# Angles from single rows, masks converted on ScalarE, and two blocks masked on TensorE, in a rotate-attend-feed-forward kernel

## The diff under test

The timestep and the two angles are loaded as single rows on one partition, and a TensorE product with a column of ones spreads them over the 128 partitions; the constants have a semaphore of their own. ScalarE rotates batch 0 (cosines) ahead of the silu. ScalarE converts the masks to addends: batch 0 in one piece before the deviations, the rest in three pieces of two tiles between the casts of the projections and one of six tiles after them. VectorE does all sine parts of the rotation (GpSimd and ScalarE did those of batches 2 and 3), those of batch 1 between the splits of the projections. For the first two blocks (16 units) of batch 0, TensorE adds the masks of all four head rows, so GpSimd has no work before the fifth load of the ring.

```diff
+FIRST_ON_PE = 2
-        t_int = sb("t_int", [P, B], I32)
+        t_int = sb("t_int", [1, B], I32)
+        row = sb("row", [1, 3 * B])
+        ones = sb("ones", [1, P])
+        def on_pe(b, u):
+            blk, j, q = unit(u)
+            return j == ON_PE or (b == 0 and blk < FIRST_ON_PE)
# SyncE
-            sp.dma_start(cst[:, :], const).then_inc(angles_in, 16)
+            sp.dma_start(t_int[0:1, :], timestep.rearrange("(o b) -> o b", o=1)).then_inc(angles_in, 16)
+            sp.dma_start(cst[:, :], const).then_inc(const_in, 16)
# GpSimd
                 for h in range(2):
-                    if 2 * (c % 2) + h != ON_PE:
+                    if not on_pe(b, 4 * c + 2 * h):
                         mask_bias(b, c, h)
-            def masks(i, lo, hi):
-                pool.wait_ge(mask_in[i], 16)
-                pool.tensor_scalar(mask_add[:, lo:hi, :], mask_raw[:, lo:hi, :], MASKED, None, ALU.mult).then_inc(mask_done, 1)
-            def rotate(b):
-                pool.wait_ge(cos_part, 2 * b + 2)
-                pool.wait_ge(sin_part, 4 * (b - 1))
-                dst = X[:, NT * b:NT * b + NT, :]
-                pool.tensor_tensor(dst, dst, rotation[:, b - 2, :, :], ALU.add).then_inc(pool_rotated, 1)
-            masks(0, 0, NT)
             pool.wait_ge(mask_done, 1)
             for c in range(2):
                 mask_load(0, c)
-            masks(1, NT, TILES)
-            for b in range(2, B):
-                rotate(b)
# ScalarE
-            act.dma_start(t_int[:, :], timestep.rearrange("(o b) -> o b", o=1).broadcast_to([P, B])).then_inc(angles_in, 16)
-            for src, at in ((theta, COS_T), (phi, COS_P)):
-                act.dma_start(angle[:, at:at + 2 * B].rearrange("p (r b) -> p r b", r=2),
-                              src.rearrange("(o r b) -> o r b", o=1, r=1).broadcast_to([P, 2, B])).then_inc(angles_in, 16)
+            for src, at in ((theta, B), (phi, 2 * B)):
+                act.dma_start(row[0:1, at:at + B], src.rearrange("(o b) -> o b", o=1)).then_inc(angles_in, 16)
             act.activation(sincos[:, :], angle[:, :], ACT.Sin).then_inc(sin_done, 1)
-            act.wait_ge(sin_done, 1)
-            act.activation(emb[:, :], sincos[:, SIN_E:COS_E + B], ACT.Silu).then_inc(silu_done, 1)
-            def sines(b): ...
+            def masks(i, lo, hi):
+                act.wait_ge(mask_in[i], 16)
+                act.activation(mask_add[:, lo:hi, :], mask_raw[:, lo:hi, :], ACT.Copy, scale=MASKED).then_inc(mask_done, 1)
+            act.wait_ge(sin_done, 1)
             cosines(0)
+            act.activation(emb[:, :], sincos[:, SIN_E:COS_E + B], ACT.Silu).then_inc(silu_done, 1)
+            masks(0, 0, NT)
...
                 cast_second(t, t)
-            for b in range(1, B):
+                if t == 0:
+                    cosines(1)
+                else:
+                    masks(1, NT + 2 * t - 2, NT + 2 * t)
+            for b in range(2, B):
                 cosines(b)
-                if b > 1:
-                    sines(b)
+            masks(1, NT + 2 * NT - 2, TILES)
             deviations(NT, TILES)
# TensorE
+            pe.wait_ge(row_in, 2)
+            pe.matmul(bank_t[0][:, 0:3 * B], ones[:, :], row[:, :], start=True, stop=True).then_inc(spread, 1)
...
-                               start=True, stop=(j != ON_PE))
-                if j == ON_PE:
+                               start=True, stop=not on_pe(b, u))
+                if on_pe(b, u):
# VectorE
+            sines(0)
+            dve.wait_ge(silu_done, 1)
+            dve.tensor_copy(emb_wide, ...).then_inc(wide_done, 1)     # was ahead of the sines
...
                 v_bias(t, t, 0, bank_of[t], 0)
+                if t > 0:
+                    sine(1, t - 1)
+            sine(1, NT - 1)
+            statistics(1)
             for b in range(1, B):
                 row_scales(b)
-            sines(1)
-            for b in range(1, B):
+            for b in range(2, B):
+                sines(b)
                 statistics(b)
```

More of the change, by code:

```diff
@@ L203, in rotate_then_attend_then_feed_forward @@
         emb_wide = ctx_tok[:, :, :].rearrange("p t d -> p (t d)").rearrange("p (c n) -> p c n", c=2 * B)
-        rotation = scores[:, 0:NT, :].rearrange("p c k -> p (c k)").rearrange("p (b t d) -> p b t d", b=2, t=NT)
         w_ada_sb = ctxT[:, :, :]
@@ L208, in rotate_then_attend_then_feed_forward @@
         angles_in = sem("angles_in")
+        const_in = sem("const_in")
+        row_in = sem("row_in")
+        spread = sem("spread")
         x_in = [sem(f"x_in{b}") for b in range(B)]
@@ L268, in rotate_then_attend_then_feed_forward @@
         hatted = sem("hatted")
-        sin_part = sem("sin_part")
-        pool_rotated = sem("pool_rotated")
         scaled_x = sem("scaled_x")
@@ L306, in left_over, with pool_masks @@
             return [of for of in range(HALVES) if 8 * (of + 1) + after >= UNITS]
+        def on_pe(b, u):
+            blk, j, q = unit(u)
+            return j == ON_PE or (b == 0 and blk < FIRST_ON_PE)
+        def pool_masks(b, u):
+            blk, j, q = unit(u)
+            return b * POOL_MASKS + 3 * blk + j + 1 - 3 * FIRST_ON_PE
         def by_dve(u):
@@ L476, in _ @@
         def _(pool):
+            pool.memset(ones[:, :], 1.0).then_inc(row_in, 1)
             pool.memset(eps[:, :], EPS).then_inc(ready, 1)
@@ L481, in _ @@
             pool.memset(V[:, :, :, ONE:ONE + 1], 1.0).then_inc(ready, 1)
-            pool.wait_ge(angles_in, 16 * 4)
+            pool.wait_ge(const_in, 16)
             pool.tensor_copy(ident_half[:, :], ident).then_inc(ready, 1)
@@ L542, in batch @@
                     elif not last:
-                        pool.wait_ge(mask_done, 2)
+                        pool.wait_ge(mask_done, NT + 1)
                         mask_load(b + 1, c - LOADS)
@@ L948, in _ @@
             pe.wait_ge(row_done, 2 * B)
-            pe.wait_ge(mask_done, 2)
+            pe.wait_ge(mask_done, 1)
             for u in range(LEAD):
@@ L953, in _ @@
             pe.wait_ge(rows_in, 16 * 6)
+            pe.wait_ge(mask_done, NT + 1)
             for b in range(1, B):
@@ L1026, in step @@
                 dve.wait_ge(angle_step, steps[0])
[L1028 to L1031, removed]
+            dve.wait_ge(angles_in, 16 * 3)
+            dve.tensor_copy(row[:, 0:B], t_int[:, :]).then_inc(row_in, 1)
+            dve.wait_ge(spread, 1)
+            dve.wait_ge(const_in, 16)
+            step(dve.tensor_copy(angle[:, COS_T:ANGLES].rearrange("p (a r b) -> p a r b", a=2, r=2),
+                                 bank_t[0][:, B:3 * B].rearrange("p (a r b) -> p a r b", a=2, r=1).broadcast_to([P, 2, 2, B])))
+            step(dve.tensor_scalar(turns[:, 0:B], bank_t[0][:, 0:B], 0.01, 4000.0, ALU.mult, ALU.mult))
+            step(dve.tensor_scalar(angle[:, SIN_E:SIN_E + 2 * B].rearrange("p (r b) -> p r b", r=2),
+                                   turns[:, 0:B].rearrange("p (r b) -> p r b", r=1).broadcast_to([P, 2, B]),
+                                   cst[:, C_FREQ:C_FREQ + 1], None, ALU.mult))
             step(dve.scalar_tensor_tensor(out=turns[:, :], in0=angle[:, :], scalar=INV_2PI,
@@ L1050, in _, with sine @@
             dve.tensor_scalar(minus[:, :], sincos[:, :], -1.0, None, ALU.mult).then_inc(minus_done, 1)
-            dve.wait_ge(silu_done, 1)
-            dve.tensor_copy(emb_wide, emb[:, :].rearrange("p (c o) -> p c o", o=1).broadcast_to([P, 8, P])).then_inc(wide_done, 1)
             dve.wait_ge(minus_done, 3)
-            def sines(b):
[L1056 to L1062, removed]
+            def sine(b, i):
+                to, fro, by, at = ((0, 1, sincos, SIN_T), (1, 0, minus, SIN_T), (2, 3, sincos, SIN_P), (3, 2, minus, SIN_P))[i]
+                if i % 2 == 0:
+                    dve.wait_ge(cos_part, 2 * b + i // 2 + 1)
+                src, dst = (v[:, NT * b:NT * b + NT, :].rearrange("p t (n e) -> p (t n) e", e=4) for v in (x_raw, X))
+                dve.scalar_tensor_tensor(out=dst[:, :, to], in0=src[:, :, fro], scalar=by[:, at + b:at + b + 1], in1=dst[:, :, to],
+                                         op0=ALU.mult, op1=ALU.add).then_inc(rotated, 1)
+            def sines(b):
+                for i in range(4):
+                    sine(b, i)
             def statistics(b):
[L1065 to L1068, removed]
+                dve.wait_ge(rotated, 4 * b + 4)
                 for i in range(NT * b, NT * b + NT):
@@ L1075, in _ @@
             sines(0)
+            dve.wait_ge(silu_done, 1)
+            dve.tensor_copy(emb_wide, emb[:, :].rearrange("p (c o) -> p c o", o=1).broadcast_to([P, 8, P])).then_inc(wide_done, 1)
             statistics(0)
@@ L1170, in await_sum @@
                 blk, j, q = unit(u)
-                if j != ON_PE:
-                    dve.wait_ge(masked, b * POOL_MASKS + 3 * blk + j + 1)
+                if not on_pe(b, u):
+                    dve.wait_ge(masked, pool_masks(b, u))
                 elif q % 2 == 0:
                     c = u // 4
```

(2 more changed lines are left out.)

## The program it belongs to

```python
# rotation of x by theta and phi, one pair of angles per batch
out = jnp.stack([x0 * ct + x1 * st, -x0 * st + x1 * ct, x2 * cp + x3 * sp, -x2 * sp + x3 * cp], axis=-1)
# layer
emb = silu(sin_emb(timestep)) @ W_ada + b_ada
scale, shift = jnp.split(emb[:, None, :], 2, axis=-1)
x = ln(src) * (1.0 + scale) + shift
q, k, v = (heads of x @ W + b for each of Wq, Wk, Wv)
scores = jnp.einsum('bhqd,bhkd->bhqk', q / math.sqrt(HEAD_DIM), k) + attention_bias
scores = jnp.where(src_mask, -jnp.inf, scores)
ctx = softmax(scores) @ v                      # per head, heads joined again
x = x + (ctx @ Wo + bo)
h = ln(x) * g2 + beta2
return x + gelu2(h @ W1 + b1) @ W2 + b2
```

## Where the time went without the edit

| what | value |
|---|---|
| median of 3 runs | 542.78 us |
| lowest, highest | 539.3, 542.83 us |
| the profiled execution's own time | 536.3 us |
| its span in the profile | 534.3 us |
| busy: TensorE, VectorE, ScalarE, GpSimd | 83%, 68%, 66%, 58% of the span |
| busy from 30 to 40 us: TensorE, VectorE, ScalarE, GpSimd | 0, 10.00, 0, 10.00 us |
| mean granted TensorE clock | 0.976 of full speed |

### Its profile

The page is one execution under the profiler, slowest core; times in us unless marked ns, Lnnn a source line. Parts: engine busy times, 40 slices in busy tenths (PEclk is TensorE's granted clock), DMA queues, the critical chain, the costliest instruction groups (busy, mean ns, idle before and its releaser), DMA issues.

```text
span 534.3 us, 10300 instructions
## 1 busy us (share of the span) xinstructions
PE 441.7 (83%) x3472; PEld 338.7 (63%) x3504; DVE 365.1 (68%) x957; ACT 352.2 (66%) x612; POOL 311.6 (58%) x243
## 2 busy tenths in 40 slices
PE   0207749699887899988999999788999789999997
PEld 0006426577665678755668766566766569887987
DVE  1895797476876867886677678777988746354451
ACT  1301769467987867798876689887999655536170
POOL 1893075639999915999880799949774040011020
PEclk9999959799999999999999999999999899999999
DMA  6930398737799874689995659998793200001011
GB/s 196 354 135 1 119 265 265 238 119 219 233 335 321 278 247 161 216 279 296 323 303 199 211 200 304 325 328 280 222 339 126 81 0 2 14 26 39 0 41 39
DMA packets 71889, 102.59 MB, mean 192 GB/s; under 512 B 5152, under 2 KB 38432, under 8 KB 71840
## 3 DMA queue, kind: packets, MB, share of 16 engines
q1 hardware_dynamic: 71152, 101.96, 59.5%
q10 hardware_dynamic: 688, 0.01, 0.1%
HBM read 87.27 MB, written 14.68 MB: 191 GB/s over the span
## 4 chain that ended last, share of the span: by engine, by line
PE 51%; POOL 7%; issue 6%; DVE 6%; ACT 6%; DMA 4%; SPq 1%; DVEq 0%; ACTq 0%; POOLq 0%
PE bank_t L871 10%; PE bank_s L856 7%; PE bank_c L882 7%; PE bank_t L976 5%; PE bank_c L992 4%; PE bank_m L992 4%; POOL ring L493 4%; DMA stack_k<-term_rows 3%; PE bank_m L797 3%; PE bank_m L911 3%; ACT scores L659 3%; PE bank_m L804 2%; PE bank_s L976 2%; PE bank_c L889 1%; PE bank_s L966 1%
## 5 line engine op out<-in xcount | busy, mean ns | idle before, releaser
L1181 DVE CUSTOM_DVE_ANT_0 scores<-bank_s,ring 128x512 f32<-128x512 f32 x256 | 170.0, 685 | 66.9 <-PE bank_s L856 32.0
L659 ACT ACTIVATE scores<-scores,row_low 128x512 f32<-128x512 f32 x256 | 178.0, 720 | 49.9 <-DVE row_low L1181 48.1
L493 POOL TENSOR_TENSOR ring<-ring,mask_add 128x1024 f32<-128x1024 f32 x96 | 206.0, 2146 | 0.0
L871 PE MATMUL bank_t<-cst,scores 128*128 128x128 f32 x1024 | 156.8, 276 | 7.8 <-ACT probs L668 4.3
L871 PEld LDWEIGHTS bank_t<-cst,scores 128*128 128x128 f32 x1024 | 128.3, 143 | 41.3 <-ACT scores L659 9.4
L856 PE MATMUL bank_s<-stack_k,stack_q 96*128 96x512 bf16 x256 | 100.3, 394 | 23.0 <-DMA stack_k<-term_rows 12.9
L668 ACT ACTIVATE probs<-bank_t 128x512 f32<-128x512 f32 x160 | 93.8, 586 | 9.4 <-PE bank_t L871 9.4
L1191 DVE COPY probs<-bank_t 128x512 f32<-128x512 f32 x96 | 65.9, 687 | 1.4 <-PE bank_t L871 1.2
L882 PE MATMUL bank_c<-probs,V 128*32 128x256 f32 x1024 | 62.5, 384 | 3.0 <-DVE ctx_tok L1206 3.0
L1298 DVE TENSOR_TENSOR gT_parts<-g_now,gT_parts 128x512 fp32r<-128x512 f32 x32 | 23.7, 771 | 43.4 <-ACT gT_parts L739 43.3
L856 PEld LDWEIGHTS bank_s<-stack_k,stack_q 96*128 96x128 bf16 x256 | 25.3, 99 | 44.2 <-DVE row_low L1181 27.0
(11 more groups left out here) (128 smaller groups left out, 554.7 us busy)
## 6 DMA issues: line engine op xcount, KB each, us to landing
ring<-in_fside_Bx16xSxS SPq DMA_DIRECT2D x128, 512.0 KB, 6.1
term_rows<-parts SPq DMA_DIRECT2D x16, 384.0 KB, 6.0
stack_q<-term_rows SPq DMA_DIRECT2D x16, 384.0 KB, 4.3
stack_k<-term_rows SPq DMA_DIRECT2D x16, 384.0 KB, 6.1
term_rows<-parts SPq DMA_DIRECT2D x16, 256.0 KB, 5.9
probs<-in_x SPq DMA_DIRECT2D x4, 512.0 KB, 9.5
term_rows<-parts SPq DMA_DIRECT2D x16, 128.0 KB, 6.1
w_raw<-in_L_cond_W SPq DMA_DIRECT2D x2, 1024.0 KB, 6.0
```

The costliest lines, as they stand in the source:

```text
L493: pool.tensor_tensor(src, src, mask_add[:, bass.ds(b * NT + q, 2), :], ALU.add).then_inc(masked, 1)
L659: act.activation(scores[:, u % NSC, :], scores[:, u % NSC, :], ACT.Exp, scale=-1.0, bias=row_low[:, u % NSC:u % NSC + 1]).then_inc(exped, 1)
L871: mm = pe.transpose(t_bank(b, u)[:, P * k:P * k + P], scores[:, u % NSC, P * k:P * k + P], ident)
L1181: dve.tensor_tensor_reduce(out=scores[:, u % NSC, :], in0=s_bank(b, u)[:, :], in1=ring[:, c % RING, u % 4 // 2, u % 2, :], scale=-1.0, sca ...
```

## On the chip

The edit saved 4.6% of the run time.

| | before | after |
|---|---|---|
| median | 542.81 us | 513.07 us |
| lowest, highest | 539.3, 545.54 us | 512.46, 517.86 us |
| span of the profiled execution | 534.3 us | 510.7 us |
| first projection, first store, first exponential | 44.87, 61.05, 75.94 us | 21.00, 37.73, 52.61 us |
| from the first exponential to the end of the span | 458.4 us | 458.1 us |

The ratio after to before is 0.954, with a 95% interval from 0.9495 to 0.9585; it is nearer to 513.07 against the 538.13 us that the kernel before took beside the experiments (0.953) than to the table's own medians (0.945). The spans differ by 23.6 us, and 23.3 of them are there when the first exponential starts: the gain was made in the prologue, and the attention and feed-forward stages kept it.

The account below looks back on a forecast made before the run. VectorE, held up by GpSimd's mask conversion, was taken to bound the prologue. Projections 21.5 us earlier make first exponentials 59.2 instead of 75.94; 16.7 less 2, about 15 off 542.78, gives 527.5 us, 520 to 534 in 8 of 10 cases.

Parts of the forecast that it names:

- First step that failed: Prologue: masks landing at 14.94 and converted in some 2.6 us, projections start at about 23.3 us instead of 44.87.
- Second step: Prologue: the rows of angles come earlier too, but the landing of the masks covers that; no gain counted.
- its 19.5: Prologue: VectorE can go on at about 19.5 us, after ScalarE's mask conversion, table load and deviations.
- Third step: Between the casts: ScalarE's three mask pieces (1.3 each) and a rotation put 3 us on the path; stores at about 42.5.
- Fourth step: After the stores: VectorE's sines and statistics, about 15 us, cost 2 us more than the way through DRAM; first exponentials 59.2.
- Fifth step: Attention: twelve more mask products add 2.6 to 5 us to TensorE, partly under waits for the bias; taken as 2.
- the 15 us of the forecast: Whole kernel: 16.7 us gained by the first exponential less 2 for mask products, about 15 off 542.78.

## Afterwards

### Why the prediction had the cause right and the size too small

The forecast was faster, to 527.5 us with a range from 520 to 534; the kernel took 513.07. The direction and the main mechanism were right, and nearly every term of the sum was taken too cautiously.

**The main cause of the gain.** GpSimd's mask conversion no longer runs while VectorE works in the prologue. VectorE's steps that read two SBUF operands stand still while a GpSimd instruction that reads SBUF runs. In the kernel before, one centring step took 14.20 us beside a conversion of 15.77, and its neighbour 0.47. Moving only the conversion to ScalarE in the kernel before brought the first exponential 16.2 us earlier and made the span 19.4 us shorter (534.3 to 514.9, ratio 0.9673). Putting only the conversion back in the changed kernel brought the first exponential 11.8 us later and the ratio to the kernel before from 0.954 to 0.976, and a split that normally takes 0.69 us took 12.75. The Trainium skill, "SBUF — State Buffer", section "SBUF: two separate sides", states this rule: VectorE with two SBUF inputs and a GpSimd operation that reads SBUF want the same pair of ports, whoever starts first keeps it for its whole instruction, and the other blocks. The traces agree: the two-input splits and centring steps were held, and an addition with one operand in PSUM took its usual 0.69 us while a 16.01 us conversion ran. That the lock lasts for the whole instruction they show only nearly: the held steps ended 1.2 to 1.5 us ahead of the end shown for the conversions.

**Why the same hold-up cost 16 us in one place and 12 in the other.** With the conversion moved in the kernel before, the first exponential came 16.2 us earlier; with it put back in the changed kernel, 11.8 later. In the kernel before, two pieces of conversion held VectorE, 3.93 us at a sine and 14.20 at the third of four tiles' centring, with all projections of TensorE behind it. With the conversion put back, the long hold-up came when the centring was over and the first tiles had been projected; the first of them was at its last split. The short conversion of batch 0, put back on GpSimd with the long one, held one centring step and left the projections at 20.87 us, against 21.00 in the changed kernel: it is the long conversion that counts there.

**First step that failed: the projections at 23.3 us; they started at 21.00.** The forecast let the masks of batch 0 land at 14.94 as before and take 2.6 us on ScalarE; they landed by 13.32 and took 1.91. The conversion was priced by the 0.64 us of an exponential of 512 elements; one copy of 2,048 costs less than four of those. The earlier landing goes with the angles: as broadcasts to 128 partitions they were 688 packets, and a weight loaded beside them took 8.1 us to land; as single rows they are 4 packets, and it took 4.5. The issue of the next weight held its queue for 2.80 us instead of 0.43, so that the masks' load was issued at 8.95 instead of 7.07; with the broadcasts back it was 3.05 us and 8.93.

**Second step: that the masks' landing covers the angles, so that their early arrival is worth nothing by itself.** With the angles alone spread by transfers again the projections started at 25.87 instead of 21.00, and the span grew by 6.0 us. What waited then was not the mask but the row scales, 2.28 us on the embedding product, which needs the sine and the silu. In the changed kernel the masks' chain does end last, as the sum has it, but only because the angles are early; the forecast did not ask whether this second chain was as early as its 19.5.

**Third step: 3 us for the mask pieces and the rotation between the casts.** From the first projection to the first store the kernel before took 16.18 us (44.87 to 61.05) and the changed one 16.73 (21.00 to 37.73), 0.55 more. ScalarE's added 4.6 us (a rotation of 1.43 and three pieces of 1.05) went for the most part where its casts had waited for VectorE and TensorE. They were not free: from the first sum to the last it is 12.46 us before and 13.66 after, 1.20 more, and 1.03 more than before when only the conversion was moved to ScalarE. The other 0.65 us came back ahead of it, where the first tile's projections took 2.82 us instead of 3.48; the runs do not show why. Two lines of the kernel before, then two of the changed one:

```profile
48.48 0.69 DVE L1111 TENSOR_TENSOR qk_full<-bank_c,b_qk 128x512 f32<-128x512 f32 x1 [4.18 <-PE bank_c L797]
...
60.94 0.42 DVE L1137 TENSOR_TENSOR V_next<-bank_t,bv_row 128x256 f32<-128x256 f32 x1
```

```profile
23.96 0.69 DVE L1116 TENSOR_TENSOR qk_full<-bank_c,b_qk 128x512 f32<-128x512 f32 x1 [3.52 <-PE bank_c L796]
...
37.62 0.42 DVE L1142 TENSOR_TENSOR V_next<-bank_t,bv_row 128x256 f32<-128x256 f32 x1
```

**Fourth step: about 2 us for VectorE's longer tail.** The forecast has the first exponential 16.7 us behind the first store. From the first store to the first exponential it is 14.88 us against 14.89. VectorE took over the sines of batches 2 and 3, but two of batch 1's four were done before the store, and GpSimd's rotation, beside which one sine had taken 2.80 us instead of 0.67, is gone. That this move of the sine parts is what kept the tail at its length was not tested by itself.

**Fifth step: 2 us for twelve mask products.** They were priced at 0.22 to 0.44 us each (the row behind that shows the 0.22) and taken to lengthen the attention stage. From the first exponential to the end it is 458.1 us after and 458.4 before. From the first to the 17th exponential, a stretch that ends behind the last of these products, it is 17.25 us with them, 17.25 in the kernel before, and 17.25 with GpSimd adding those masks again: they cost nothing there that shows. In that last kernel the first exponential came 5.2 us later and the span grew by 2.8, so a GpSimd at rest during the prologue is part of the gain.

Four of the five add up: 2.3 and 2.5 us (first and third), 1.8 (fourth) and 2 to 2.3 (fifth) make the difference between the 15 us of the forecast and the 23.6 of the spans. The parts taken away one at a time brought the first exponential 11.8 us (masks), 5.8 (angles) and 5.2 (products) later, 22.8 of the 23.3. In span they cost 8.0, 6.0 and 2.8 us, 16.8 in all: what is missing lies behind the first exponential, where single executions differ.

**What stays open.** The medians differ by 29.7 us and the spans by 23.6; the ratio, 0.954, is 25 us of 542.81. Executions of the kernel before lay between 533.8 and 545.54 us over all comparisons, its profiled one at 536.3, so some 5 us of the median's drop are not explained by the traces. From the first exponential to the end, single executions took between 454.3 and 458.4 us, in an order that follows neither the mask products nor the place of the conversion: the changed kernel 458.1, and with only the masks put back 454.3. These two differ in one stretch: to the 17th exponential both took 17.25 us, from the 17th to the 33rd 32.4 and 28.1, and from there to the end 408.4 and 408.9. In that stretch TensorE was stopped 3.98 us ahead of the transposes of batch 1 in the first, and the granted clock of the 10 us around it was 0.66; in the second the stop was 2.21 us and the granted clock 1.00 (the third number from the end of the lines below, the changed kernel's first). That this is the cause of the 3.8 us was not tested.

```profile
72.60:82.60 10.00, 8.03 (x38) 6.52 (x39) 5.29 (x17) 3.63 (x6) 6.38 (x5) 0.66 0.77 251
```

```profile
84.40:94.40 10.00, 9.49 (x87) 7.30 (x88) 6.50 (x20) 6.21 (x11) 4.64 (x5) 1.00 0.71 250
```

### What to carry to other kernels

When one VectorE step lasts many times its twins, look for the GpSimd instruction that runs beside it: the step waits for nearly all of that instruction, and what is queued behind the step waits too. Here ScalarE did in 7.8 us the conversion that kept GpSimd for 21.6. A row that every partition needs was cheaper as one small transfer and a product with ones than as a transfer broadcast to 128 partitions (the first exponential came 5.8 us earlier), and other transfers landed sooner. When several waits end near one another, price each chain by itself before calling one of them covered, and price new work that falls into an engine's waits by what it delays and not by its length: here 4.6 us on ScalarE cost 1.2, and twelve products nothing that shows.

### What the runs showed that was not expected

- VectorE's held step ends ahead of the end that is shown for GpSimd: at 42.72 against 44.17 in the kernel before, at 41.17 against 42.35 with the masks put back. Spans on GpSimd are rough, so this may be its record and not an early release. Beside the additions of 2.37 us the held step ends 0.3 us behind the end shown (25.45 against 25.18 with only the masks moved).
- A short GpSimd instruction holds VectorE too, but only one step each: with the additions back in the prologue, centring steps of 2.33 and 0.47 us alternate, one held by each addition of 2.37 us.
- Three broadcasts of 10 KB in all, with 688 packets on their queue, took up to 8.8 us to land, and beside them a 512 KB weight took 7.5 us instead of 4.5.
